# First head pair re-ordered on every engine, and norm and gate work moved behind the second maxima

## The chip, the cores and the metric

The kernel runs on the 8 NeuronCores of one Trainium2 chip. Every core has two of the 16 batches and does the same work; nothing is exchanged. The time is the device time of the slowest core, in microseconds (us).

## The reference

```python
def reference(x, W_qkv, W_o, Wr, Wi, Wo):          # x: 16 x 512 x 128, fp32
    x = x + 0.5 * ffn(layernorm(x))                # first expert layer
    x = x + attention(layernorm(x))                # 16 heads of 64, causal, rotary on 32 of 64
    x = x + 0.5 * ffn(layernorm(x))                # second expert layer

def ffn(x):                                        # 8 experts, the best 2 per token, no nonlinearity
    probs = softmax(x @ Wr); topk_p, topk_i = top_k(probs, 2)
    return sum over the chosen e of topk_p[e] * (x @ Wi[e] @ Wo[e])
```

Since an expert is two linear maps, the kernel multiplies Wi[e] and Wo[e] once into M. Each large fp32 product is made of three: high times high, high times low and low times high, where a factor is split into a rounded high part and the rest (W_hi and W_lo, M_hi and M_lo, xT_hi and xT_lo).

## The kernel before, in words

Heads are worked in pairs, 8 pairs p per batch and two batches b per core. TensorE (PE), ScalarE (ACT), VectorE (DVE) and GpSimd (POOL) each have an order of their own, written out by hand in a prologue, a body over the pairs, and an epilogue; semaphores tie them together. The prologue does the first norm, the router and the expert layer of batch 0, then the attention norm, and the Q and K products of pairs 0 and 1. The expert layers and norms of the other batch are woven into the pairs by tables: `EXTRAS` (PE, ACT, DVE and POOL, by pair and slot), `VECTOR` (what DVE does in places a to f: S is norm statistics, A norm application, G ranking of experts, P gates) and `ROUTE_EXP`.

A pair's scores come in three units (`UNITS`): unit 0 is the fourth 128-row tile of queries, unit 1 the third and the first, unit 2 the second, each for two heads. A unit passes through these steps: scores on PE (L487) into one of five banks that rotate (`UNIT_BANKS` = 0, 1, 2, 5, 6), maxima with the causal mask on DVE (L1053), exponentials on ACT (L729), turning by transposes on PE into the same bank (L501), copy out on ACT (L741, `copy_pt`). The scores of unit 2 wait for the first copy of unit 0 of the same pair, for its bank. Unit 2 is turned in the next pair, where also the product with the values (L518) into bank 7, the spread of the denominators (L529) and the normalisation (DVE, L1078) take place. Within a pair p, PE also makes Q and K of pair p + 2 (L466, L467, L470); DVE rotates each by a product with the cosines (L1012) and a shuffle (L1013), and POOL finishes it with a product (L1218) and a sum (L1222). The first pair's are turned by a routine of its own, `first_pair` (L1019 to L1040), with ACT's raw copy of Q (L789) and POOL's product (L1310). Values are made in 8 pieces V0 to V7 (L378 to L380), copied out by ACT (L719).

All products other than scores go through two shared banks, 3 and 4, in turn. `whole_order` lists them in the order in which PE makes them, and class `Banks` gives each a bank, and the reader (ACT or DVE) of the unit two places before as what it waits for. POOL makes W_lo in six pieces (`lower_weights`, L1287) once ACT has made W_hi; all of them come in its prologue, the last five between the attention norm and L1310. Piece 1 (counted from 0) is what V0 to V3 need, piece 2 what pairs 2 and 3 need, piece 3 V4 to V7, piece 4 pairs 4 and 5, piece 5 pairs 6 and 7. `keep_warm` (L385) multiplies zeros.

Names of the steps: a pair's body on DVE runs maxima of unit 0, place a, rotation of Q, place b, maxima of unit 1, rotation of K, places c and d, maxima of unit 2, normalisation, place e, inversion of the denominators (L1063, L1066). The pair 1 of the second batch has in place b the application of a norm (L882), its pair 5 gates (L932 to L953); in the first batch pair 2 has gates and pair 5 norm statistics (L865 to L875) there. POOL's reciprocal root for a norm is L1209.

## Time and profile before

| | us |
|---|---|
| median of 3 runs (lowest, highest) | 277.85 (277.73, 278.11) |
| the profiled execution | 278.04 |
| its spans, core 0 to 7 | 274.1, 274.4, 274.4, 272.6, 275.9, 274.4, 273.6, 274.6 |
| granted TensorE clock, core 4 | 0.944 |
| busy on core 4: PE, DVE, ACT, POOL | 244.9, 186.5, 159.1, 125.7 |

The profile is of core 4, the slowest. Its times count from the first instruction. A granted clock of 1.00 is the higher of TensorE's two levels, 0.50 the lower. In the timeline and the chain, a matmul's end is modelled, so the distance between starts is the better measure. In brackets stands the idle time before an instruction and what ended it.

### The profile page before, as it was taken

Reading aid. Unit: us, or ns where it says so; the run is one execution under the profiler, and the core shown is the slowest. Engines: PE = TensorE matmul, PEld = TensorE weight load, DVE = VectorE, ACT = ScalarE, POOL = GpSimd, SP = SyncE. Lnnn points to the kernel's source line nnn. Section 1 sums busy time; section 2 is a strip of 40 time slices with the busy share of each in tenths; the row PEclk is TensorE's granted clock in tenths of the full one; section 3 lists DMA queues with packets and bytes.
Section 4 is the critical chain, followed back from the end, with each engine's and each line's share of the span. In section 5 each row is a group of like instructions: output and inputs, shape, how many; then the busy total and the mean of one; then the engine's idle time right before and its main releaser. Section 6 shows DMA issues by size and latency. Waiting matters only on the chain.

```text
span 275.9 us, 4431 instructions; the slowest of 8 cores (272.6 to 275.9 us)
## 1 busy us (share of the span) xinstructions
PE 244.9 (89%) x1405; PEld 163.9 (59%) x1405; DVE 186.5 (68%) x625; ACT 159.1 (58%) x488; POOL 125.7 (46%) x124
## 2 busy tenths in 40 slices
PE   8995767989969999989999995998999969999990
PEld 6784424646545767655766663754758635677860
DVE  2796664476879686878666469487585964751596
ACT  1354025556756738286668763776865378681723
POOL 3054953077156669664370605352633330404375
PEclk9999865699999999999999999799999979999997
DMA  6980000000000000000000000000000000000001
GB/s 126 308 277 1 0 0 1 0 0 2 1 0 4 0 0 2 2 0 2 0 0 2 1 2 1 0 0 2 0 1 2 0 0 2 1 1 2 0 27 49
DMA packets 4326, 5.69 MB, mean 21 GB/s; under 512 B 592, under 2 KB 2896, under 8 KB 4176
## 3 DMA queue, kind: packets, MB, share of 16 engines
q1 hardware_dynamic: 3744, 5.22, 6.7%
q10 hardware_dynamic: 560, 0.20, 0.3%
q8 instruction: 11, 0.18, 0.3%
q14 instruction: 11, 0.09, 0.1%
HBM read 4.89 MB, written 0.52 MB: 20 GB/s over the span
## 4 chain that ended last, share of the span: by engine, by line
PE 63%; DVE 15%; ACT 9%; POOL 5%; issue 5%; DMA 2%; SPq 0%; DVEq 0%; POOLq 0%; ACTq 0%
PE banks L487 14%; PE banks L501 12%; PE banks L518 10%; ACT probs L729 5%; PE banks L549 5%; PE banks L378 4%; PE banks L380 3%; PE banks L379 3%; DVE probs L1053 3%; PE banks L466 2%; POOL W_lo L1287 2%; ACT probsT L741 2%; DMA probsT<-in_L_ffn_Wo_dram 2%; PE banks L385 2%; DVE rot L1013 2%
## 5 line engine op out<-in xcount | busy, mean ns | idle before, releaser
L729 ACT ACTIVATE probs<-probs,negmax 128x512 f32<-128x512 f32 (+3 forms) x128 | 70.5, 553 | 41.9 <-DVE negmax L1053 41.9
L1053 DVE CUSTOM_DVE_ANT_0 probs<-banks,causal 128x512 f32<-128x512 f32 (+3 forms) x128 | 56.2, 486 | 45.6 <-PE banks L487 45.6
L1218 POOL TENSOR_TENSOR rot<-rot,tables 128x512 f32<-128x512 f32 x30 | 38.3, 1278 | 76.8 <-DVE rot L1013 76.0
L741 ACT ACTIVATE probsT<-banks 128x512 f32<-128x512 f32 (+3 forms) x128 | 47.3, 431 | 31.1 <-PE banks L501 31.0
L487 PE MATMUL banks<-rot 64*128 64x512 f32 (+3 forms) x256 | 50.2, 491 | 14.0 <-ACT probsT L741 11.9
L501 PEld LDWEIGHTS banks<-ident,probs 128*128 128x128 f32 x320 | 37.1, 147 | 20.9 <-issue 18.0
L501 PE MATMUL banks<-ident,probs 128*128 128x128 f32 x320 | 49.4, 292 | 0.0
L487 PEld LDWEIGHTS banks<-rot 64*128 64x128 f32 x256 | 21.6, 193 | 31.9 <-ACT probsT L741 18.3
L1222 POOL TENSOR_TENSOR rot<-rot 128x512 f32<-128x512 f32 x30 | 38.7, 1291 | 2.4
L518 PE MATMUL banks<-probsT,V 128*64 128x512 f32 (+3 forms) x256 | 38.0, 439 | 0.1
L518 PEld LDWEIGHTS banks<-probsT,V 128*64 128x64 f32 x256 | 16.9, 136 | 22.5 <-issue 19.6
L729 ACT ACTIVATION_READ_ACCUMULATOR probs<-probs,negmax 128x1 f32 x128 | 24.1, 189 | 0.0
L1236 POOL TENSOR_TENSOR Z<-Z 128x512 f32<-128x512 f32 x8 | 10.7, 1336 | 27.2 <-DVE Z L969 25.8
L1012 DVE TENSOR_TENSOR rot<-banks,tables 128x512 f32<-128x512 f32 x30 | 20.6, 686 | 3.0 <-PE banks L470 3.0
L385 PE MATMUL banks<-zeros 128*128 128x512 f32 x69 | 21.0, 456 | 1.3 <-POOL zeros L1292 1.3
L1013 DVE STREAM_SHUFFLE rot<-banks 128x512 f32<-128x512 f32 x30 | 22.0, 734 | 0.0
L385 PEld LDWEIGHTS banks<-zeros 128*128 128x128 f32 x69 | 14.9, 223 | 4.7 <-POOL zeros L1292 1.3
L1209 POOL TENSOR_TENSOR rstd<-var_eps,minus_half 128x4 f32<-128x4 f32 x6 | 6.1, 1020 | 24.6 <-DVE var_eps L875 24.5
L466 PE MATMUL banks<-xT_hi,W_hi 128*128 128x512 f32 x32 | 15.9, 497 | 1.6 <-issue 1.3
L549 PE MATMUL banks<-WoT,OT 128*128 128x128 f32 x128 | 15.7, 276 | 0.0
L549 PEld LDWEIGHTS banks<-WoT,OT 128*128 128x128 f32 x128 | 15.1, 192 | 0.4 <-issue 0.2
L378 PE MATMUL banks<-M_hi,xT_hi 128*128 128x512 f32 x32 | 14.0, 438 | 0.5 <-DVE xT_lo L896 0.5
(100 smaller groups left out, 349.5 us busy)
## 6 DMA issues: line engine op xcount, KB each, us to landing
wn<-in_L_attn_W_qkv_dram SPq DMA_DIRECT2D x1, 1024.0 KB, 7.7
probsT<-in_L_ffn_Wi_dram SPq DMA_DIRECT2D x2, 256.0 KB, 5.1
probsT<-in_L_ffn_Wo_dram SPq DMA_DIRECT2D x2, 256.0 KB, 5.7
wn<-in_L_attn_W_qkv_dram SPq DMA_DIRECT2D x1, 512.0 KB, 10.8
WoT<-in_L_attn_W_o_dram SPq DMA_DIRECT2D x1, 512.0 KB, 11.1
tables<-in_cos_q_dram SPq DMA_DIRECT2D x1, 256.0 KB, 8.1
tables<-in_sin_q_dram SPq DMA_DIRECT2D x1, 256.0 KB, 8.4
tables<-in_cos_k_dram SPq DMA_DIRECT2D x1, 256.0 KB, 8.6
```

The lines of the kernel that those rows point to most:

```text
L378: pe.matmul(o, l_hi, r_hi, start=True, stop=False)
L385: pe.matmul(o, zeros[:, 0:P], zeros[:, :], start=True, stop=True)
L487: mm = pe.matmul(unit_bank(pair, u, a)[:, at:at + n], rot[OWN[a], r, 0, q], rot[OWN[a], r, 2, 0:n], start=(i == UNITS[u][0]), stop=(i == U ...
L501: mm = pe.transpose(unit_bank(pair, u, a)[:, to:to + P], probs[:, a, at:at + P], ident[:, :])
L518: mm = pe.matmul(banks[a * DK:(a + 1) * DK, O_BANK, j * P:S], V[:, j, hd * DK:(hd + 1) * DK], probsT[:, a, j, j * P:S], start=(j == 0), st ...
L549: mm = pe.matmul(o[:, i * P:(i + 1) * P], OT[:, p, i * P:(i + 1) * P], WoT[:, p, :], start=(p == pairs[0] and (i == 0 or last and i == QT ...
L729: ex = act.activation(probs[:, a, cols], probs[:, a, cols], ACT.Exp, scale=-1.0, bias=negmax[:, a, i:i + 1], accum_out=den[:, p % 2, i, a: ...
L741: cp = act.activation(probsT[:, a, 0:i + 1, i * P:(i + 1) * P], of.rearrange("p (j c) -> p j c", c=P), ACT.Copy)
L1013: dve.stream_shuffle(rot[:, r, n + 1, :], o, mask=swap).then_inc(shared_read_dve, 1)
L1053: mx = dve.tensor_tensor_reduce(probs[:, a, cols], unit_bank(pair, u, a)[:, at:at + (i + 1) * P], causal[:, S - (i + 1) * P:S], -1.0, 3e38 ...
L1218: pool.tensor_tensor(rot[:, r, n + 1, :], rot[:, r, n + 1, :], tables[:, n + 1, :], ALU.mult).then_inc(sin_done, 1)
L1222: pool.tensor_tensor(rot[:, r, n, :], rot[:, r, n, :], rot[:, r, n + 1, :], ALU.add).then_inc(qk_sum, 1)
```

## The change

The prologue's order of products becomes K0, Q0, K1, V0, V1, Q1, V2, ahead of the first scores; K1 goes to bank 6, V0 and V2 to bank 7, which are idle then, and the rest alternates between banks 3 and 4 as before. Four zero matmuls follow. In pair 0 the scores of unit 1 follow those of unit 0 at once, and V3 comes after them. The scores of unit 2 of pair 0 wait for the reader of bank 6. POOL makes W_lo's piece 1 in the prologue, pieces 2 and 3 in pair 0, 4 in pair 1, 5 in pair 2. In every pair, place b moves behind the maxima of unit 1 and the rotation of K on DVE, and behind the sum of K on POOL; the router's exponentials on ACT move ahead of those of unit 0.

```diff
+WARM_SCORES = 4
 FIRST_VALUES = {
-    'mid': [('V', 0, 0), ('V', 0, 1)],
-    'end': [('V', 0, 2)],
-    'late': [('V', 0, 3)],
+    'mid': [('V', 0, 3)],
 }
-PROLOGUE = [("T1", 0, 0), ("L1", 0, 0), ("T", 0, 0), ("K", 0, 0), ("Q", 0, 0), ("K", 0, 1), ("Q", 0, 1)]
+PROLOGUE = [("T1", 0, 0), ("L1", 0, 0), ("T", 0, 0), ("K", 0, 0), ("Q", 0, 0), ("K", 0, 1), ("V", 0, 0), ("V", 0, 1),
+            ("Q", 0, 1), ("V", 0, 2)]
+SHARED_BANKS = [3, 4]
+ELSEWHERE = {("K", 0, 1): 6, ("V", 0, 0): 7, ("V", 0, 2): 7}
+LOWER_WEIGHTS = {0: (2, 3), 1: (4,), 2: (5,)}
...
     def bank(self, *unit):
-        return self.place(*unit) % 2
+        if unit in ELSEWHERE:
+            return ELSEWHERE[unit]
+        alternating = [u for u in self.units if u not in ELSEWHERE]
+        return SHARED_BANKS[alternating.index(unit) % 2]
 
     def free(self, kind, b, shift, index=0):
-        n = self.place(kind, b, shift, index)
-        if n < 2:
+        unit = (kind, b + shift, index)
+        same = [u for u in self.units[:self.units.index(unit)] if self.bank(*u) == self.bank(*unit)]
+        if not same:
             return None
-        k, bb, i = self.units[n - 2]
-        who = reader_of((k, bb, i))
-        return who, self.read[who](k, bb, 0, i)
+        who = reader_of(same[-1])
+        return who, self.read[who](same[-1][0], same[-1][1], 0, same[-1][2])
...
@@ TensorE, scores
                             pe.wait_ge(pt_copied, taken_before + 1)
+                        if pair == 0 and u == 2:
+                            pe.wait_ge(shared_read_dve, shared.read["dve"]("K", 0, 0, 1))
@@ TensorE, prologue
                         project(0, 0, 0, ("K", "Q"), WARM_PARTS)
-                        project(0, 0, 1, ("K", "Q"))
+                        project(0, 0, 1, ("K",))
+                        values(0, 0, 0)
+                        values(0, 0, 1)
+                        project(0, 0, 1, ("Q",))
+                        values(0, 0, 2)
+                        keep_warm(banks[:, UNIT_BANKS[3], :], WARM_SCORES)
@@ TensorE, body
                                     project(b, nsh, pn, ("Q",))
-                            run(extras(p, "mid", first, last), b)
+                                run(extras(p, "mid", first, last), b)
                             scores(b, p, 1)
-                            if started:
+                            if not started:
+                                run(extras(p, "mid", first, last), b)
+                            else:
@@ ScalarE, prologue and body
                         act.activation(rot[:, 0, 0, :], bank_of("Q", 0, 0, 0), ACT.Copy).then_inc(first_raw, 1)
+                        for j in range(3):
+                            values(0, 0, j, True)
...
+                            route_exps(b, p, "mid", first, last)
                             exps(b, p, 0)
-                            route_exps(b, p, "mid", first, last)
@@ VectorE, body
                             run(extras(p, "mid", first, last), b)
-                            own(b, p, "b", first, last)
                             maxima(b, p, 1)
                             if started and more:
                                 rotate(b, nsh, pn, 2)
+                            own(b, p, "b", first, last)
                             own(b, p, "c", first, last)
@@ GpSimd, prologue and body
-                        for n in range(1, len(W_PIECES)):
-                            lower_weights(n)
+                        lower_weights(1)
...
                             run(extras(p, "mid", first, last), b)
-                            roots(b, p, "b", first, last)
                             if started and more:
                                 sum_rotated(b, nsh, pn, 2)
-                            roots(b, p, "cd", first, last)
+                            for n in LOWER_WEIGHTS.get(p, ()) if first else ():
+                                lower_weights(n)
+                            roots(b, p, "bcd", first, last)
```

Left out are the places that ask for a bank by its new name, and the wait of the expert layers at the edges, which now finds by its bank which product has to wait for the router's logits to be read.

## Rows read from the trace of the kernel before

**Rows 1.** The page: granted PE clock in forty slices, and the chain by engine.

```profile
PEclk9999865699999999999999999799999979999997
...
PE 63%; DVE 15%; ACT 9%; POOL 5%; issue 5%; DMA 2%; SPq 0%; DVEq 0%; POOLq 0%; ACTq 0%
```

**Rows 2.** Chain of waits, 35 to 60 us (columns: start us, us, what).

```profile
35.28 0.70 DVE rot L1040
...
36.12 1.67 PE banks L487 x4
...
42.12 2.06 PE banks L487 x8
...
47.58 1.22 PE banks L487 x4
...
56.08 0.74 DVE rot L1013
...
57.52 0.25 PE banks L378
...
58.24 1.06 PE banks L487 x4
```

**Rows 3.** Timeline, 31 to 45 us: start, us, engine, line, operation, count, idle before.

```profile
31.06 0.60 ACT L789 ACTIVATE rot<-banks 128x512 f32<-128x512 f32 x1 [3.58 <-PE banks L470]
...
32.90 1.16 DVE L1032 TENSOR_TENSOR rot<-rot 128x512 f32<-128x512 f32 x1
...
44.16 0.56 DVE L1053 CUSTOM_DVE_ANT_0 probs<-banks,causal 128x384 f32<-128x384 f32 x1 [3.74 <-PE banks L487]
```

**Rows 4.** Windows: stretch, length, busy PE, PEld, DVE, ACT, POOL, granted clock, DMA.

```profile
34.00:36.00 2.00, 0.00 (x0) 0.00 (x0) 1.43 (x4) 0.00 (x0) 1.18 (x1) 1.00 0.00 0
...
172.00:176.00 4.00, 3.41 (x14) 2.64 (x15) 2.01 (x7) 3.44 (x11) 2.54 (x2) 0.64 0.00 2
```

**Rows 5.** Timeline of core 3, the fastest: its second pair's first scores.

```profile
55.28 1.13 PE L487 MATMUL banks<-rot 64*128 64x512 f32 x4
```

**Rows 6.** Timeline, 75 to 85 us: third pair of the first batch.

```profile
76.43 1.28 POOL L1222 TENSOR_TENSOR rot<-rot 128x512 f32<-128x512 f32 x1
76.44 1.31 DVE L948 TENSOR_TENSOR chosen<-expo,taken 128x32 f32<-128x32 f32 x1
...
78.00 0.56 DVE L1053 CUSTOM_DVE_ANT_0 probs<-banks,causal 128x384 f32<-128x384 f32 x1
...
81.42 0.70 PE L487 MATMUL banks<-rot 64*128 64x256 f32 x4 [2.34 <-ACT probsT L741]
...
84.48 0.70 PE L487 MATMUL banks<-rot 64*128 64x512 f32 x2
```

**Rows 7.** Timeline, 120 us: sixth pair of the first batch.

```profile
120.39 0.70 PE L487 MATMUL banks<-rot 64*128 64x256 f32 x4 [0.43 <-ACT probsT L741]
```

**Rows 8.** Timeline, 166 to 178 us: second pair of the second batch.

```profile
166.09 3.17 DVE L882 TENSOR_SCALAR xn<-X,meanvar,rstd 128x128 f32<-128x128 f32 x4
...
169.19 0.54 DVE L1053 CUSTOM_DVE_ANT_0 probs<-banks,causal 128x384 f32<-128x384 f32 x1
...
172.59 0.74 PE L487 MATMUL banks<-rot 64*128 64x256 f32 x4 [3.44 <-ACT probsT L741]
...
173.36 0.42 DVE L1053 CUSTOM_DVE_ANT_0 probs<-banks,causal 128x256 f32<-128x256 f32 x1 [1.47 <-PE banks L487]
...
174.83 0.64 ACT L741 ACTIVATE probsT<-banks 128x384 f32<-128x384 f32 x2
...
177.65 1.13 PE L487 MATMUL banks<-rot 64*128 64x512 f32 x4
```

**Rows 9.** Timeline, 218 to 227 us: sixth pair of the second batch.

```profile
218.35 0.19 DVE L948 TENSOR_TENSOR chosen<-expo,taken 128x32 f32<-128x32 f32 x1
...
219.65 0.55 DVE L1053 CUSTOM_DVE_ANT_0 probs<-banks,causal 128x384 f32<-128x384 f32 x1
...
226.30 1.82 PE L487 MATMUL banks<-rot 64*128 64x512 f32 x4
```

More of the change, by code:

```diff
@@ L168, in __init__ @@
         self.read = {who: Counts([u for u in units if reader_of(u) == who]) for who in ("act", "dve")}
-    def place(self, kind, b, shift, index=0):
-        return self.ready.at[(kind, b + shift, index)] - 1
     def bank(self, *unit):
-        return self.place(*unit) % 2
+        if unit in ELSEWHERE:
+            return ELSEWHERE[unit]
+        alternating = [u for u in self.units if u not in ELSEWHERE]
+        return SHARED_BANKS[alternating.index(unit) % 2]
     def free(self, kind, b, shift, index=0):
-        n = self.place(kind, b, shift, index)
-        if n < 2:
-            return None
-        k, bb, i = self.units[n - 2]
-        who = reader_of((k, bb, i))
-        return who, self.read[who](k, bb, 0, i)
+        unit = (kind, b + shift, index)
+        same = [u for u in self.units[:self.units.index(unit)] if self.bank(*u) == self.bank(*unit)]
+        if not same:
+            return None
+        who = reader_of(same[-1])
+        return who, self.read[who](same[-1][0], same[-1][1], 0, same[-1][2])
 def build(nc, x, w_qkv, w_o, w_r, w_i, w_out, cos_q, sin_q, cos_k, sin_k, ident_d, rank_d, mask_d, out):
@@ L317, in build @@
                 asem(n) for n in ("pv_ready", "inv_done", "wide_done", "o_done"))
-            SHARED_BANK, O_BANK = 3, 7
+            O_BANK = 7
             tokens = x.rearrange("b (t p) d -> p (b t) d", p=P)
@@ L373, in claim @@
                             pe.wait_ge(shared_read_act if free[0] == "act" else shared_read_dve, free[1])
-                        return banks[:, SHARED_BANK + shared.bank(*unit), :]
+                        return banks[:, shared.bank(unit[0], unit[1] + unit[2], unit[3] if len(unit) > 3 else 0), :]
                     def split_product(o, l_hi, l_lo, r_hi, r_lo):
@@ L416, in edge_experts @@
                             u = 2 * t + c
-                            if u == 2 * QT - 1:
+                            if EDGE_BANK[u] == shared.bank("L" + w, b, 0):
                                 pe.wait_ge(shared_read_act, shared.read["act"]("L" + w, b, 0))
@@ L547, in out_project @@
                                 elif last and i == 0:
-                                    o = banks[:, SHARED_BANK + shared.bank("O", b, sh, part), :]
+                                    o = banks[:, shared.bank("O", b + sh, part), :]
                                 mm = pe.matmul(o[:, i * P:(i + 1) * P], OT[:, p, i * P:(i + 1) * P], WoT[:, p, :],
@@ L582, in prologue @@
                         pe.wait_ge(padded, 1)
-                        keep_warm(banks[:, SHARED_BANK, :], WARM_START)
+                        keep_warm(banks[:, SHARED_BANKS[0], :], WARM_START)
                         products(0)
@@ L659, in bank_of @@
                         act.wait_ge(shared_ready, shared.ready(*unit))
-                        return banks[:, SHARED_BANK + shared.bank(*unit), :]
+                        return banks[:, shared.bank(unit[0], unit[1] + unit[2], unit[3] if len(unit) > 3 else 0), :]
                     def high(w, b, sh):
@@ L831, in bank_of @@
                         dve.wait_ge(shared_ready, shared.ready(*unit))
-                        return banks[:, SHARED_BANK + shared.bank(*unit), :]
+                        return banks[:, shared.bank(unit[0], unit[1] + unit[2], unit[3] if len(unit) > 3 else 0), :]
                     def tile_stats(b, i):
@@ L1094, in finish_attention @@
                         dve.wait_ge(half_projected, 1)
-                        o = banks[:, SHARED_BANK + shared.bank("O", b, 0, p // 2), early]
+                        o = banks[:, shared.bank("O", b, p // 2), early]
                         dve.tensor_tensor(x_early, o.rearrange("p (t d) -> p t d", d=D), x_early, ALU.add).then_inc(half_added, 1)
```

## The prediction

> **What bounds the kernel now.** I read the spans of the cores first, then the page, the chain of waits, the timeline around each hole in that chain, and the windows with the granted clock. The profiled execution took 278.04 us for a slowest span of 275.9 us (core 4), so 2.1 us lie around the span; its time is 0.2 us over the median of 277.85. The chain is 63% PE and 15% DVE [rows 1]: in most of the 16 head pairs PE is hardly without work, and such a pair takes about 12.0 us (from the second pair's start to the fourth's, less pair 2's hole: (84.48 - 58.24 - 2.34) / 2 [rows 2, 6]). Time can only be won where the chain leaves PE. Two kinds of such places touch this change.
>
> The first is the first pair. PE is idle for all of 34 to 36 us [rows 4], and then its granted clock is at the lower of its two levels (1.2 instead of 2.4 GHz) for slices 6 to 8 of the page, roughly 36.5 to 53.5 us on this core [rows 1]. There the scores are waited for: scores of unit 0 start at 36.12, of unit 1 at 42.12 behind two value products that wait for banks, of unit 2 at 47.58, and the second pair starts at 58.24 by the chain [rows 2], 58.17 by the timeline. The other kind is norm or gate work on DVE between the rotation of Q and the maxima of unit 1. It holds those maxima, and through ScalarE's exponentials and the copy that frees a bank, PE's scores of unit 2: PE idles 2.34 us in pair 2 of the first batch [rows 6], 0.43 in pair 5 [rows 7], 3.44 in pair 1 of the second batch [rows 8].
>
> **The first pair, part by part.** The product of Q0 ends near 31.02, since ScalarE's raw copy starts at 31.06 and ends at 31.66 [rows 3]. A product is three matmuls 0.23 to 0.24 apart at full clock, 0.72 from the first to what follows [rows 2]. Behind Q0, PE now runs K1, V0, V1, Q1, V2 almost without a wait: K1, V0 and V2 have banks 6 and 7, V1 needs K0 read (31.75), Q1 needs Q0 read (32.98), V2 needs ScalarE's copy of V0 (about 33.3). That is 5 x 0.70 from 30.87, so 34.45, and four zero matmuls of 0.23 bring it to 35.4.
> Meanwhile POOL has four weight pieces of about 1.4 us each fewer before its product for Q0; before, this product ran from 33.45 to 35.18. It can start at 31.7 and be done at 33.0. On DVE, L1032 took 1.16 us beside POOL's work [rows 3] where the like L1040 takes 0.70 [rows 2]; I expect about 0.7. So L1040 starts near 34.3 instead of 35.28 and ends near 35.0, and the first scores start at 35.4, PE's own end, instead of 36.12. The five products thus cost nothing before the scores except the last 0.4, which is the four zero matmuls; if one bank wait were longer they would be late by that wait, at most the 1.6 us that POOL's product took from its start to L1040 before.
> At full clock scores of a unit take 1.06 [rows 2]. Unit 1 follows at once, at 36.5 instead of 42.12. DVE rotates K1 (two instructions, 1.25; such a rotation ended at 56.82 [rows 2]) until 36.2, has the maxima of unit 0 from 36.55 to 37.9 and rotates Q1 until 39.15. Then the maxima of unit 1 start, 39.15 against 44.16 [rows 3]: 5.0 us earlier. From there to the scores of unit 2 it took 3.42 (44.16 to 47.58), all ScalarE, so they start at 42.6. The new wait ahead of them, for K1 out of bank 6, was over at 36.2; queued behind it are all later PE instructions, and none waits.
> POOL: product for Q0 to 33.0; sum of K1 36.3 to 38.9; sum of Q1 39.25 to 41.9; two weight pieces to 44.7; then the reciprocal root (1.02) to 45.7. Value product V4 waits for the second piece. PE is done with unit 2 and the first turning near 43.9, so V4 starts at 44.75 and about 0.8 us of PE is lost. V4 takes 0.70 or, at the lower clock, some 1.3 (unit 0's scores of 1.06 [rows 2] took 1.82 there [rows 9]); then a turning, then Q2 from about 47.0. DVE rotates Q2 and K2 when they are ready, 48.4 to 51.0; the norm's transposes need the bank of Q2 and V5 that of K2, so V5 starts at 51.05 and the second pair at 51.8. Since V3 is no longer in this tail, these two rotations (2 x 1.25) are what is late next. Against 58.17 this is 6.4 us.
> I take less for the kernel. The clock will fall again: between 39.2 and 42.6 PE has nothing, and 34 to 36 was such a hole and was followed by the lower level. When it falls and returns differs by core; core 3, the fastest, starts its second pair at 55.28 [rows 5] against 58.17, and this 2.9 us is the spread of the spans (272.6 to 275.9). An unlucky core will have the lower clock until 52 or so, and start its pair at 52.4 with a part of it slow. I take 5.3 for the slowest core. Bounds: 2.3, where the lower clock lasts into the second pair (three more microseconds), and 7.0, where no core loses the clock.
>
> **Work behind the second maxima.** In each place I take the undelayed start of the maxima of unit 1, and then what the moved work does to the maxima of unit 2, for it is now in front of those, and behind it on DVE are also the normalisation of the pair before and the inversion.
> The moved work is slow because of POOL. A gate step of 0.19 us [rows 9] took 1.31 when POOL's sum of 1.28 began with it [rows 6], and the four applications of the norm took 3.17 us [rows 8]. It used to meet POOL's work for Q; behind the rotation of K it meets POOL's work for K, again two instructions. It is the same stall in another place, with another cover: there ScalarE is at the exponentials of unit 1.
> - Second batch, pair 1: maxima of unit 1 at 166.15 instead of 169.19, and unit 2 scored at 169.65 instead of 172.59. The norm work runs 168.9 to 172.0, so unit 2's maxima start at 172.0, 1.35 earlier than 173.36. From those maxima to the end of the first copy took 2.1 (173.36 to 175.47) [rows 8]; with a value copy and a turning, 1.1, the next pair starts at 175.2 instead of 177.65. Gain 2.4, bounds 1.35 and 3.4, the lower clock of 172 to 176 (0.64 on the mean [rows 4]) being saved in the last.
> - Second batch, pair 5: maxima of unit 1 at 216.85 instead of 219.65 [rows 9], gates behind K until about 222.7, next pair 2.1 later at 224.8 instead of 226.30. Its first scores took 1.82 at the lower clock [rows 9] against 1.06; with the clock kept 0.7 more. Gain 2.2, bounds 1.1 and 2.8.
> - First batch, pair 2: maxima of unit 1 at 74.95 instead of 78.00 [rows 6]. The gates start at 77.65 and meet three POOL instructions, the two sums of K (to 80.4) and weight piece 5 (to 81.8), which is new there. If each holds one step, unit 2's maxima start at 82.0 and the next pair at 84.05; if one gap lets two steps through, as L948 got through in 0.19 us at 218.35 [rows 9], at 80.7 and 82.8. Against 84.48 [rows 6] this is 0.4 or 1.7. I take 0.9, nearer the first, for both steps of rows 6 were held.
> - First batch, pair 5: at most PE's idle 0.43 [rows 7]; the norm's root now follows the sum of K, and its application starts where it did. I take 0.3, lower bound 0.
> Weight piece 4 lies behind POOL's sums in pair 1, whose results are needed a pair later: no cost; with that cover gone 1.3. The exponentials of the router move ahead of unit 0's, 0.2 us of ScalarE before a wait: nothing.
> The Trainium skill (SBUF — State Buffer, "Who interferes with whom") calls the port pair that VectorE and GpSimd share an exclusive lock: a VectorE instruction with two SBUF inputs waits out a whole GpSimd instruction. The held steps of rows 6 agree. Applied strictly to pair 2 with its third POOL instruction, that rule speaks against the move and gives the 0.4; the passage at 218.35 allows the 1.7, which would be 0.8 more than in my sum.
>
> **Sum.** 5.3 + 0.9 + 0.3 + 2.4 + 2.2 = 11.1; 278.04 - 11.1 = 266.9 us.
>
> **Rivals.**
> *The moved work holds the second unit.* All four places pay only what unit 2's maxima gain: 0.4 + 0 + 1.35 + 1.1 = 2.85. For it speaks that POOL's K sums follow the K rotation as closely as the Q sums did; against it that ScalarE is busy then and PE has the value products. 278.04 - 5.3 - 2.85 = 269.9.
> *The clock stays down into the second pair.* The first pair pays 2.3 and the rest 5.8: 269.9 as well. For it: PE waits for V4 and again for the two rotations, and core 4 stayed low for 17 us before. Against it: from V4 to K2 PE is busy without a break.
> *Everything hides.* No clock loss in pair 0 (7.0), gates through the gaps (1.7 + 0.4 + 3.4 + 2.8): 15.3, so 262.7.
> *Slower.* The lower clock holds from 43 us through pairs 1 and 2. A PE-bound pair of 12 us then costs some 8 more, an estimate from unit 0's scores of 1.82 against 1.06 [rows 2, 9]. Two pairs: 278.04 - 11.1 + 16 = 283. It decides against the change from about one and a half such pairs; one alone gives 275.
> *The change doesn't do what it says.* If the five products end late, the first scores are not earlier and unit 1 comes 1.6 later: 268.5, inside the range and in the forecast.
>
> **How the numbers follow.** Forecast 266.9 with 0.57; moved work holds 0.15 and clock into pair 1 0.12, both 269.9; everything hides 0.09; slower 0.04; one slow pair that just cancels 0.03. The range 263.0 to 271.0 leaves out half of the best case, the two last and the tails of the two at 269.9. This kernel's runs tell 0.2% apart. Faster by more: 0.93; within: 0.02; slower: 0.05, which takes in a little of the cancelling case.
>
> **What would show it.** Right: scores of unit 1 within 1.2 us of unit 0; scores of unit 2 near 42.6; V4 starting just after the second weight piece in pair 0; the second pair near 52; in the second batch, pair 1, maxima of unit 1 at once behind Q's shuffle and L882 at some 3 us behind K's. Wrong: first scores later than 36.1; the granted clock low at 55 us; PE idle before the scores of unit 2 as long as now; or a new wait of the tail, which I take to move as a block because it hangs on the last pair alone.

## The result and the profile after

| | kernel before | changed kernel |
|---|---|---|
| time, median of 4 executions each | 277.89 us (277.73 to 278.11) | 283.06 us (282.27 to 284.05) |
| ratio, 95% interval | | 1.0197 [1.017, 1.0225] |
| profiled execution, its slowest span | 278.04, 275.9 us | 282.96, 281.1 us |
| granted clock of the chain's core, slices 9 to 25 of the page | 0.9 or more [rows 1] | 0.8 to 0.9 |

Slower by 5.2 us where 266.9 was forecast. The page of the changed kernel (granted clock, chain by engine):

```profile
PEclk9997786888888888888888888888999999999997
...
PE 77%; DVE 10%; POOL 4%; ACT 3%; issue 3%; DMA 2%; SPq 0%; DVEq 0%; POOLq 0%; ACTq 0%
```

PE's share of the chain rose from 63% [rows 1] to 77%, though the change adds only four zero matmuls to PE. The clock row shows why: in slices 8 to 28, from 49 to 197 us, it stands at 8. The spans of two of the eight cores with their mean clock, the shortest and the longest:

```profile
core 2: 278.2 us, clock 0.881
...
core 6: 281.1 us, clock 0.871
```

It is so on all eight: 0.871 to 0.881, spans 278.2 to 281.1. The windows of core 6 (stretch, length, busy PE, PEld, DVE, ACT, POOL with counts, granted clock, DMA share, GB/s):

```profile
34.00:36.00 2.00, 2.00 (x11) 1.54 (x9) 1.97 (x5) 1.16 (x2) 0.00 (x0) 1.00 0.03 8
36.00:38.00 2.00, 2.00 (x10) 0.98 (x10) 1.45 (x4) 0.04 (x1) 0.74 (x1) 0.85 0.00 0
...
190.00:194.00 4.00, 4.00 (x29) 2.64 (x26) 0.96 (x4) 2.75 (x9) 3.65 (x3) 0.81 0.00 0
194.00:196.00 2.00, 1.16 (x8) 0.88 (x8) 1.75 (x7) 1.54 (x7) 0.00 (x0) 0.81 0.00 0
196.00:198.00 2.00, 1.77 (x9) 1.04 (x10) 0.84 (x2) 0.83 (x4) 0.00 (x0) 0.96 0.00 0
198.00:202.00 4.00, 4.00 (x22) 2.00 (x23) 4.00 (x18) 3.10 (x11) 1.71 (x2) 1.00 0.02 4
```

The granted clock falls to 0.81 behind the first products (by cores at 34.5 to 36.4 us), is at 0.50 for 3.4 to 6.8 us of the first pair (from 41.5 us on the first core, until 50.0 on the last), then at 0.81 again, and comes back to 1.00 at 193.5 to 196.5 us. 0.81 is neither of the two levels of which the prediction spoke. On every core the return lies beside the first wait of PE that is longer than 1 us since the first pair, 1.07 us on most cores. This is the one of core 6:

```profile
196.23 1.16 PE L495 MATMUL banks<-rot 64*128 64x512 f32 x4 [1.07 <-ACT probsT L756]
```

Neighbouring cores (0 and 1, 2 and 3, 4 and 5, 6 and 7) fall and return together, within 0.25 us, and the return is 0.1 to 0.6 us behind the end of this wait on the earlier of the two, even where the other has not begun its own. In each pair of cores one such return was traced, and waits of 0.6 us before it did not bring it; that the wait is the cause is not shown. Of the other three executions of this first measurement one (284.05) had all cores low; in 283.17 the cores 2 to 5 kept a mean clock of 0.976 to 0.983 and had spans of 260.8 to 263.8, and in 282.27 cores 6 and 7 had 0.971 and 0.976 and spans of 262.4 and 263.3, while the others were low at 278 to 281. One kernel, one execution, and some 18 to 20 us between its cores: that was the first sign that the work itself had become shorter, and that 283 us was the price of a clock.

In what follows an execution is called low where some of its cores show this 0.81 for a long part; the medians count it, the ratios leave it out, except in the first measurement, where no other execution was had.

### The profile page after: what moved, and what is told of

It reads as the page before. It is cut to its first block, busy times and chain, and to the rows that moved or that the text cites. A ratio compares the mean times of both kernels' runs of the same rounds, so it can differ in the third digit from the quotient of the medians.

```text
span 281.1 us, 4438 instructions; the slowest of 8 cores (278.2 to 281.1 us)
## 1 busy us (share of the span) xinstructions
PE 258.9 (92%) x1409; PEld 173.8 (62%) x1409; DVE 186.2 (66%) x625; ACT 160.2 (57%) x488; POOL 125.1 (44%) x124
## 4 chain that ended last, share of the span: by engine, by line
PE 77%; DVE 10%; POOL 4%; ACT 3%; issue 3%; DMA 2%; SPq 0%; DVEq 0%; POOLq 0%; ACTq 0%
PE banks L495 17%; PE banks L526 14%; PE banks L509 14%; PE banks L557 6%; PE banks L471 4%; PE banks L383 4%; PE banks L385 3%; PE banks L384 3%; PE banks L390 3%; PE banks L472 3%; PE banks L475 3%; PE banks L537 2%; DMA probsT<-in_L_ffn_Wo_dram 2%; DVE X L1005 1%; DVE probs L1070 1%
## 5 line engine op out<-in xcount | busy, mean ns | idle before, releaser
L756 ACT ACTIVATE probsT<-banks 128x512 f32<-128x512 f32 (+3 forms) x128 | 47.9, 433 | 45.8 <-PE banks L509 45.8
L495 PE MATMUL banks<-rot 64*128 64x512 f32 (+3 forms) x256 | 53.1, 518 | 5.9 <-ACT probsT L756 5.9
L509 PEld LDWEIGHTS banks<-ident,probs 128*128 128x128 f32 x320 | 38.9, 151 | 22.6 <-issue 20.3
L509 PE MATMUL banks<-ident,probs 128*128 128x128 f32 x320 | 51.7, 303 | 0.0
L526 PE MATMUL banks<-probsT,V 128*64 128x512 f32 (+3 forms) x256 | 42.8, 482 | 0.1
L495 PEld LDWEIGHTS banks<-rot 64*128 64x128 f32 x256 | 23.0, 205 | 24.6 <-issue 13.0
L526 PEld LDWEIGHTS banks<-probsT,V 128*64 128x64 f32 x256 | 18.4, 148 | 25.9 <-issue 22.5
L557 PE MATMUL banks<-WoT,OT 128*128 128x128 f32 x128 | 17.1, 292 | 0.0
L471 PE MATMUL banks<-xT_hi,W_hi 128*128 128x512 f32 x32 | 17.1, 533 | 0.0
L557 PEld LDWEIGHTS banks<-WoT,OT 128*128 128x128 f32 x128 | 16.5, 207 | 0.3 <-issue 0.2
```

Source lines behind the costliest of these rows:

```text
L471: pe.matmul(o, W_hi[:, w, cols], xT_hi[""][:, :], start=True, stop=False)
L495: mm = pe.matmul(unit_bank(pair, u, a)[:, at:at + n], rot[OWN[a], r, 0, q], rot[OWN[a], r, 2, 0:n], start=(i == UNITS[u][0]), stop=(i == U ...
L509: mm = pe.transpose(unit_bank(pair, u, a)[:, to:to + P], probs[:, a, at:at + P], ident[:, :])
L526: mm = pe.matmul(banks[a * DK:(a + 1) * DK, O_BANK, j * P:S], V[:, j, hd * DK:(hd + 1) * DK], probsT[:, a, j, j * P:S], start=(j == 0), st ...
L557: mm = pe.matmul(o[:, i * P:(i + 1) * P], OT[:, p, i * P:(i + 1) * P], WoT[:, p, :], start=(p == pairs[0] and (i == 0 or last and i == QT ...
L756: cp = act.activation(probsT[:, a, 0:i + 1, i * P:(i + 1) * P], of.rearrange("p (j c) -> p j c", c=P), ACT.Copy)
```

## The experiments

All kernels compute the whole of the reference; where matmuls are added their result is used by nothing.

### Each half alone

Kernel e1: the kernel before with only the moved norm and gate work.

```diff
-own(b, p, "b", first, last)
 maxima(b, p, 1)
 if started and more: rotate(b, nsh, pn, 2)
+own(b, p, "b", first, last)
...
+route_exps(b, p, "mid", first, last)
 exps(b, p, 0)
-route_exps(b, p, "mid", first, last)
...
-roots(b, p, "b", first, last)
 if started and more: sum_rotated(b, nsh, pn, 2)
-roots(b, p, "cd", first, last)
+roots(b, p, "bcd", first, last)
```

> The kernel before with only the second part of the change: place b behind the second maxima and K's rotation (VectorE and GpSimd), the router's exponentials ahead of unit 0's. The changed kernel ran with a granted clock of 0.81 on every core of the profiled execution from about 35 to 195 us. Theory B (the burst of products ahead of the first scores brings the clock down): the clock stays at 1.00 here apart from the falls of before, and the time is 278 less the 5.8 us of my four places, 272 (269 to 275). Theory N (the moved norm work brings it down): 0.81 shows here too and the time is above 280.

Kernel e2: the changed kernel with these lines put back, so that the first pair's change stands alone.

> The changed kernel with place b and the router's exponentials put back: only the first pair is changed. Theory B: 0.81 for some 160 us as in the changed kernel, time 283 to 287. Theory N: no 0.81, time 278 - 5.3 = 272.7.

Kernel e3: the changed kernel without its four zero matmuls.

```diff
-WARM_SCORES = 4
+WARM_SCORES = 0
```

> The changed kernel without the four zero matmuls. Theory Z (they close the gap between products and scores, and this unbroken stretch brings the clock down): 1.00, time 266 to 267. Theory B (the products themselves, whose operands are real data): still 0.81 from about 35 us on most cores, time 282 to 284.

Kernel e4: the changed kernel with the values behind the scores of unit 1.

```diff
 FIRST_VALUES = {
-    'mid': [('V', 0, 3)],
+    'mid': [('V', 0, 0), ('V', 0, 1), ('V', 0, 2), ('V', 0, 3)],
...
-project(0, 0, 1, ("K",))
-values(0, 0, 0)
-values(0, 0, 1)
-project(0, 0, 1, ("Q",))
-values(0, 0, 2)
+project(0, 0, 1, ("K", "Q"))
```

Left out are the same change in `PROLOGUE` and ScalarE's copies of the three values, which go with them. K1 and Q1 stay ahead of the first scores.

> The changed kernel with V0, V1 and V2 behind the scores of unit 1 in pair 0, so that only K1 and Q1 lie between Q0 and the first scores. Theory B: 2.1 us of products less in the stretch before 35 us, so the clock stays at 1.00 after the first pair; unit 2's scores move little, since ScalarE's chain sets them, time 266 to 269. Rival (any dense stretch near 35 to 40 us does it, also scores of both units followed by values): 0.81 again, 282 to 284.

The kernel before took 277.93 beside these four, and no execution was low (4 of each kernel, 7 of the kernel before):

| kernel | median us (range) | ratio, 95% |
|---|---|---|
| e1, norm work alone | 272.70 (272.61 to 273.02) | 0.9823 [0.9801, 0.9846] |
| e2, first pair alone | 273.24 (273.11 to 273.52) | 0.9842 [0.9819, 0.9865] |
| e3, no zeros | 267.71 (266.90 to 267.76) | 0.9642 [0.9617, 0.9668] |
| e4, values after | 265.88 (265.20 to 266.27) | 0.9573 [0.9547, 0.9599] |

Each half gains what the prediction's terms give it, 5.2 and 4.7 us against 5.8 and 5.3. Together that is 9.9, and e3, which has both, gained 10.2. So neither half loses anything while the clock is granted. The theory that the burst of products brings the low clock asked for 283 us or so in e2 and e3, and none of their eight executions was low. Why the first measurement was slow these runs don't tell, since the whole change did not run beside them unaltered.

### The changed kernel again, and what fills PE ahead of the scores

Kernel e5 is the changed kernel, unaltered. In e6 its four zero matmuls are four real ones:

```diff
-keep_warm(banks[:, UNIT_BANKS[3], :], WARM_SCORES)
+for _ in range(WARM_SCORES):
+    pe.matmul(banks[:, UNIT_BANKS[3], :], W_hi[:, 0, 0:P], xT_hi[""][:, :], start=True, stop=True)
```

e7 is e4 without zeros; e8 is e3 once more.

> The changed kernel, unaltered, beside its variants on the same chip; none of the four variants before showed a granted clock of 0.81. Theory C (only the full combination of products, zero matmuls and moved work crosses the limit): 0.81 from 35 us on most cores, 282 to 284. Theory K (it lies with the chip or its condition on that day, not in the kernel alone): granted clock 1.00 and 267 to 269, one of both levels mixed between runs if it is near its limit.

> The changed kernel with four matmuls on W_hi and xT_hi in the place of the four on zeros (their result is not used and is written over by the scores). Same length, same instructions, real data. If the limit is on what the operands toggle, it falls to 0.81 here at least as often as in the changed kernel, 282 to 286. If the clock depends on PE's busy time alone, the time equals the changed kernel's within 1 us.

> Values behind the scores of unit 1, as in the fourth run, and no zero matmuls either. If the zeros are what keeps the clock at 1.00 through pair 0 there, the clock falls again near 41 us and the time is 267 to 269; if the products and scores alone are dense enough it stays at 265.9.

> The changed kernel without the zero matmuls once more, now beside the unaltered one. Theory Z or C: 1.00 here and 267.7, while the unaltered kernel has 0.81 and 283. Theory K: both at 1.00 within 1 us of each other, or both at 0.81 in part of the runs.

| kernel | median us (range) | ratio, 95% | low |
|---|---|---|---|
| before | 277.75 (277.25 to 279.15) | | 0 of 11 |
| e5, changed kernel | 267.04 (266.55 to 282.68) | 0.9609 [0.9585, 0.9633] | 1 of 6 |
| e6, four real | 266.37 (266.18 to 266.72) | 0.9583 [0.9560, 0.9607] | 0 of 4 |
| e7, values after, no zeros | 267.07 (266.69 to 267.24) | 0.9605 [0.9582, 0.9629] | 0 of 4 |
| e8, no zeros | 274.51 (266.05 to 284.72) | none | 2 of 4 |

The changed kernel takes 267.0 us, 0.1 from the forecast, in five executions, and in the sixth, with cores 6 and 7 low, 282.7. In e8 the values lie in two heaps, 266.05 and 266.73 against 282.28 and 284.72, so its median describes neither. The zeros are not what brings the low clock, since it comes without them.

### More work ahead of the scores

The next theory: a long dense stretch at the place of the first scores is the trigger, and real operands weigh more than zeros. e9 has 16 of the real matmuls in the changed kernel, e10 16 zero ones, e11 is e4 again, e12 is the kernel before with 16 real ones:

```diff
 project(0, 0, 1, ("K", "Q"))
+for _ in range(16):
+    pe.matmul(banks[:, UNIT_BANKS[3], :], W_hi[:, 0, 0:P], xT_hi[""][:, :], start=True, stop=True)
```

> The changed kernel with 16 matmuls on real data (W_hi by xT_hi, result unused) in the place of its four on zeros: the dense stretch before the first scores grows by 12 x 0.23 = 2.8 us. So far 0.81 came in the changed kernel's four executions of the first measurement and in 1 of its 6 later ones, in 2 of 8 without zeros, in none of 4 with four real matmuls, in none of 22 of the kernel before. If the length of this dense stretch on real data decides, 0.81 shows in most executions here; the others take 267 + up to 2.8. If it does not decide, 0.81 stays as rare as in the second measurement (at most 1 in 6).

> The same length with zeros. If data decide, no more 0.81 than in the changed kernel (0 or 1 of 6) and up to 269.8 us; if the busy time alone decides, as often as with 16 real ones.

> The best version so far, values behind the scores of unit 1, once more: 265.9 (265.2 to 266.6), with no execution at 0.81 if a shorter stretch of products ahead of the first scores keeps it under the limit; if its 0 of 4 was luck, one or two of six at 282.

> The kernel before with 16 matmuls on real data behind Q1, so that its PE is busy from 33 us to the first scores. If a dense stretch on real data before the scores is all it takes, 0.81 shows in part of the executions here too, at 290 or more; if what follows (scores of unit 1 at once, values, turnings) has to be dense as well, none does, and the time is 278 plus 1 to 2 us for the later scores, less what the kept clock gives back, 275 to 280.

| kernel | median us (range) | ratio, 95% | low |
|---|---|---|---|
| before | 277.58 (276.93 to 290.64) | | 1 of 17 |
| e9, sixteen real | 270.97 (268.36 to 271.60) | 0.9745 [0.9710, 0.9781] | 0 of 6 |
| e10, sixteen zeros | 269.03 (268.70 to 269.80) | 0.9708 [0.9690, 0.9726] | 0 of 5 |
| e11, values after | 266.48 (265.75 to 267.10) | 0.9604 [0.9585, 0.9624] | 0 of 4 |
| e12, before with sixteen real | 277.74 (276.90 to 287.02) | 1.0006 [0.9989, 1.0022] | 1 of 13 |

The theory finds no support. Four times the work in the same place brought no low execution in eleven, with either kind of operand. And the kernel before has them too: 290.64, cores 0 to 3 at 0.864 to 0.881. But a short form of it came with the real operands: in the profiled execution of e9, of 268.88 us, 0.81 stands on cores 2 and 3 behind the sixteen matmuls, at 38.4 and 38.6 us, for 7 and 8 us, and is over by 54 us. Core 2:

```profile
34.00:38.00 4.00, 4.00 (x18) 2.88 (x18) 1.14 (x3) 0.46 (x1) 2.57 (x2) 1.00 0.00 0
38.00:42.00 4.00, 3.86 (x23) 2.46 (x19) 3.20 (x12) 2.01 (x5) 0.49 (x1) 0.83 0.01 2
```

In e10, with zeros, no core has it there. This is one profiled execution of each, too few to say that operands matter, or that they don't.

In e12 the profiled execution, 277.74, shows the 0.81 where no edit of mine reaches, ahead of the first pair. Windows of its core 0:

```profile
12.00:16.00 4.00, 4.00 (x21) 3.27 (x20) 3.83 (x16) 1.35 (x3) 0.59 (x1) 1.00 0.99 315
16.00:20.00 4.00, 4.00 (x18) 3.27 (x17) 4.00 (x15) 3.32 (x14) 2.66 (x5) 0.95 0.76 255
20.00:24.00 4.00, 3.35 (x13) 2.40 (x11) 3.36 (x20) 3.51 (x9) 1.86 (x3) 0.81 0.01 3
28.00:32.00 4.00, 3.46 (x10) 2.44 (x9) 1.81 (x5) 0.60 (x1) 3.71 (x3) 0.61 0.00 0
34.00:38.00 4.00, 4.00 (x19) 3.02 (x19) 2.71 (x7) 0.00 (x0) 1.87 (x2) 1.00 0.00 0
```

0.81 is there at 20 to 24 us, in the prologue, and gone at 34. The other three profiled executions of this chip (e9, e10, e11) have it too, on the same four cores, 0 to 3, from 18 or 19 us, in one stretch of 15 us or in two of 3 to 9 us, and so do those of e13 and e14, for 4 us. None of the other profiled executions has it there. So this clock is bound neither to the changed kernel nor to its first pair, and how often it comes goes by the chip too, or by its state at the time.

### How often

Repeats of the changed kernel (e13, e16, e17) and of the version with the values after (e14, e18), with one new edit, e15: e4 with the moved work one step later still, on VectorE alone. e13 and e14 ran on the chip of e5 to e8, e15 and e16 on another, e17 and e18 on a third.

```diff
 rotate(b, nsh, pn, 2)
-own(b, p, "b", first, last)
 own(b, p, "c", first, last)
 own(b, p, "d", first, last)
 maxima(b, p, 2)
+own(b, p, "b", first, last)
```

> The changed kernel a third time, where the job lands on another chip. 0.81 has come in all 4 executions of the first measurement, in 1 of 6 of the second, in none of 6 with 16 real matmuls on a third chip, and there once in 17 for the kernel before. If the chip decides how often, its count here may be anything but those executions at 1.00 take 267. If the first count was luck and the rate is about one in six everywhere, one or none here.

> Values behind the scores of unit 1, on the same chip in turn with the changed kernel. So far at 1.00 in all of 8 executions. If the order of the first pair's products decides, it stays at 265.9 to 266.5 also where the changed kernel falls to 0.81. If only the chip decides, both fall in like shares.

> Values behind the scores of unit 1, and place b on VectorE one step later still, behind the maxima of unit 2. In the changed kernel at 1.00 the applications of the norm (3.33 us) hold unit 2's maxima in pair 1 of the second batch, from 161.3, where the scores are there, to 162.99, and the gates in the two other pairs from about 72.9 to 73.5 and 211.6 to 212.5. If they are what the next pair waits for, up to 1.7 + 0.6 + 0.9 = 3.2 us less than the version without this, 263 to 265. If PE's other work (values, the turning of the norm, a bank's copy) ends as late, under 1 us less, 265.5 to 266.3; if the norm's turning or the normalisation now waits for the moved work, more than 266.5.

> The changed kernel a fourth time. Executions at 1.00 take 267; the count of those at 0.81 over 160 us stands at 4 of 4, 1 of 6 and 0 of 5 in its three measurements. If the chip decides, it may be high or nil here, and the untouched kernel before beside it shows such executions too if it is high.

> The changed kernel a fifth time, in turn with the version of the next run and the kernel before. Executions with cores at 0.81 for 160 us so far: 8 of 21, against 2 of 59 for the kernel before (four chips) and 0 of 17 for the version of the next run. If the burst of products ahead of the scores matters, one to four of six here.

> Values behind the scores of unit 1. At 1.00 it takes 265.9 to 266.5. If the burst ahead of the scores matters, no execution or one at 0.81 while the changed kernel has more; if dense work after the scores does it as well, like shares (its near relative, with place b one step later, had one of 5).

| kernel | median us (range) | ratio, 95% | low | before beside it |
|---|---|---|---|---|
| e13, changed | 266.26 (265.38 to 266.95) | 0.9605 [0.9579, 0.9632] | 0 of 5 | 277.33, 1 of 9 low |
| e14, values after | 266.25 (265.89 to 267.16) | 0.9599 [0.9576, 0.9621] | 0 of 5 | same |
| e15, b behind third | 266.81 (266.59 to 285.36) | 0.9606 [0.9581, 0.9630] | 1 of 5 | 277.43, 0 of 11 |
| e16, changed | 274.36 (266.31 to 283.21) | 0.9599 [0.9563, 0.9635] | 3 of 6 | same |
| e17, changed | 268.01 (265.84 to 293.71) | 0.9622 [0.9587, 0.9657] | 2 of 6 | 277.88, 0 of 11 |
| e18, values after | 266.72 (265.64 to 267.27) | 0.9591 [0.9566, 0.9616] | 0 of 4 | same |

Low cores came in whole pairs of neighbours: 6 and 7; 0 and 1; 4 to 7; 0 to 3; and in the first measurement 0, 1, 6 and 7, or 0 to 5, or all eight. The one low execution of the kernel before beside e13 took 300.99, cores 0 to 3 at a mean of 0.82. The two low ones of e17 took 292.86 and 293.71, with one pair of cores at a mean of 0.81 to 0.82 and spans of 291 to 292, and its neighbour pair at 0.89 to 0.90 and 276 to 277. So a low execution of the changed kernel took some 16 to 27 us more than one that was not low.

Counted over all measurements, the changed kernel was low in 10 of 27 executions (4 of 4, 1 of 6, 0 of 5, 3 of 6, 2 of 6), the kernel before in 2 of 70 (one more, 281.05 with four cores at 0.92 to 0.95, is not counted). In the four measurements in which both were repeated together, after the first, it is 6 of 23 against 1 of 42; by Fisher's exact test so uneven a split comes by chance in 6 of 1000 cases, if executions are taken as independent. That the change makes the low clock more frequent is therefore likely, and it doesn't hang on the first measurement. The chip alone doesn't decide: on one and the same chip the changed kernel was low in 1 of 6 (e5) and then in 0 of 5 (e13), and where it was low in 3 of 6 and 2 of 6 the kernel before beside it was low in none of 22. Which part of the change does it was not found: e1 and e2 were 0 of 4 each, e3 and e8 2 of 8, e6 0 of 4, e9 0 of 6, e10 0 of 5, the version with the values after (e4, e11, e14, e18) 0 of 17, its variants e7 0 of 4 and e15 1 of 5. Against the changed kernel on the same chip the values-after version stands at 0 of 9 to 2 of 11, which proves nothing; that it avoids the low clock is open.

## The prediction, point by point

**The step that failed** is the one on the clock: "its granted clock is at the lower of its two levels (1.2 instead of 2.4 GHz)", two levels and no other, with every term outside of the first pair priced at a granted clock that stays as the one profile of before had it. The term was zero and measured 16 us. That profile could not have shown it: none of its eight cores has any 0.81. The pairs 1 to 14 of the profiled execution, from the second pair's start to the last one's, took 243.11 - 53.11 = 190.0 us at mostly 0.81, and the same stretch of e13 took 225.65 - 52.01 = 173.6; the first pair took 16.85 against 16.90. So 16.4 us lie in the low stretch, and 283.06 - 266.26 = 16.8 is the difference of the medians. Twenty-six microseconds of either kernel, the changed kernel of the first measurement ahead:

```profile
84.00:110.00 26.00, 26.00 (x145) 17.48 (x142) 15.96 (x49) 14.04 (x45) 16.67 (x17) 0.81 0.00 1
```

And e13:

```profile
84.00:110.00 26.00, 26.00 (x165) 17.42 (x164) 20.58 (x63) 14.93 (x49) 18.54 (x21) 1.00 0.00 1
```

PE is busy for all of both stretches, with 145 matmuls in the one and 165 in the other. The two cores are not at the same work there, so the price is better read from the pairs' lengths. Numbered from 0 through both batches, pair 6 took 13.64 us where it takes 11.52 in e13, pair 7 13.92 for 11.97, pair 8 16.07 for 13.68: 1.16 to 1.18 times as long, where 1/0.81 would be 1.23. So in pairs where PE has no hole some three quarters of the lower clock are paid. Pair 9, the second of the second batch, where PE waits for other engines, took 14.39 for 14.48, and paid nothing.

The rival called Slower gave 283 and a place, "from 43 us through pairs 1 and 2", at the 1.2 GHz level. The number agrees with the result by chance. In the profiled execution the clock was at 0.81, from about 35 to 195 us, on all eight cores. Its chance of 0.04 rested on the 1.2 GHz level lasting through two pairs, which no run shows.

The Trainium skill (TensorE: Matmul & The Clock Gate, Part 1) describes a peak-current limit: 13/16 of the clock once three cores of one die run dense matmuls, within about 5 to 20 us, held while the load lasts, and not set off by all-zero operands. I overlooked it as a rival, and it was the one to name: 13/16 is 0.8125, the 0.81 of the windows, and PE was busy for 4.00 of 4.00 us from 28 to 32 us on all eight cores, some 7 us ahead of the onset. That it is held while the load lasts agrees with the first measurement, where it ended beside PE's first wait of over 1 us, 1.07 us. What the page says of operands neither e9 nor e10 settles. The runs differ from it in whether it acts, and on which cores. 17 of 27 executions of the changed kernel and 68 of 70 of the kernel before were not low, with the same work on eight cores, and two cores of a die alone were low in e5 and e16. Taken strictly the rule would have slowed both kernels alike, by an estimate of some 16 us or more each from the pairs above, and left the difference of 11 us.

**The kernel's own work came out at the forecast sum, its terms did not all.** Seventeen executions of the changed kernel that were not low took 265.4 to 268.7 us, with same-chip ratios of 0.960 to 0.962, 10.5 to 11.1 us: the sum was 11.1. That it fits so closely is in part luck, since terms were off by up to 1.6 us, to both sides. Term by term from e13 (profiled execution 265.38, span 263.6 on core 5, which has no 0.81), whose page has

```profile
PEclk9999797799999999999999999799999999999998
...
PE 62%; DVE 19%; ACT 5%; issue 5%; POOL 5%; DMA 2%; SPq 0%; DVEq 0%; POOLq 0%; ACTq 0%
```

PE has 62% of the chain, where it had 63% [rows 1], and the clock is under 0.9 in slice 5, ahead of the scores, in 7 and 8, the first pair, in 26 and in the last.

First pair (timeline of e13: start, us, engine, line, operation, count, idle before in brackets):

```profile
31.34 1.30 POOL L1326 TENSOR_TENSOR rot<-rot,tables 128x512 f32<-128x512 f32 x1 [3.99 <-ACT rot L804]
...
32.44 0.75 DVE L1049 TENSOR_TENSOR rot<-rot 128x512 f32<-128x512 f32 x1
...
34.09 1.09 PE L390 MATMUL banks<-zeros 128*128 128x512 f32 x4
...
35.11 2.00 PE L495 MATMUL banks<-rot 64*128 64x512 f32 x12
...
38.86 0.53 DVE L1070 CUSTOM_DVE_ANT_0 probs<-banks,causal 128x384 f32<-128x384 f32 x1
...
42.26 0.70 PE L495 MATMUL banks<-rot 64*128 64x256 f32 x4 [2.90 <-ACT probsT L756]
...
44.64 0.76 PE L383 MATMUL banks<-W_hi,xT_hi 128*128 128x512 f32 x1 [0.64 <-POOL W_lo L1304]
...
52.01 1.13 PE L495 MATMUL banks<-rot 64*128 64x512 f32 x4
```

The first scores come at 35.11 (forecast 35.4), units 0 and 1 in one run of twelve matmuls, maxima of unit 1 at 38.86 (39.15), scores of unit 2 at 42.26 (42.6), V4 at 44.64 behind the weight piece (44.75), second pair at 52.01 (51.8 to 52.4), against 36.12, 42.12, 44.16, 47.58 and 58.17 for all but V4 [rows 2, 3]. L1049 took 0.75 where POOL's work had made 1.16 of it [rows 3]. The pair and its earlier start are worth 58.17 - 52.01 = 6.2, near the 6.4 that the part by part account gave, though the clock did fall, to 0.50 from 42.9 to 49.7 us. The deduction to 5.3 for an unlucky core was too large; it leaned on a spread of the spans of 2.9 us, which was 275.9 - 272.6 = 3.3. Pair 1 gave another 0.7, which no term had, so that this place paid 6.9, against my upper bound of 7.0. It is not the clock, which was at 1.00 in pair 1 of either kernel (windows 56 to 64 us of the kernel before, 52 to 56 of e13). In the kernel before PE waits there, ahead of a Q product:

```profile
60.37 0.47 PE L466 MATMUL banks<-xT_hi,W_hi 128*128 128x512 f32 x1 [0.48 <-issue]
```

It starts 1.14 us behind the transposes before it, and in e13 the like product starts 0.42 behind them, without a wait. What held it the trace does not name.

Pair 2 of the first batch, gates:

```profile
70.84 1.27 POOL L1235 TENSOR_TENSOR rot<-rot,tables 128x512 f32<-128x512 f32 x1
70.85 1.32 DVE L958 TENSOR_TENSOR taken<-rank,rank_table 128x32 f32<-128x32 f32 x1
...
72.20 1.33 POOL L1239 TENSOR_TENSOR rot<-rot 128x512 f32<-128x512 f32 x1
72.20 0.19 DVE L965 TENSOR_TENSOR chosen<-expo,taken 128x32 f32<-128x32 f32 x1
...
72.50 1.08 DVE L970 TENSOR_TENSOR gate<-chosen,inv_total 128x32 f32<-128x32 f32 x1
...
73.50 0.41 DVE L1070 CUSTOM_DVE_ANT_0 probs<-banks,causal 128x256 f32<-128x256 f32 x1
...
75.73 0.70 PE L495 MATMUL banks<-rot 64*128 64x512 f32 x2 [0.48 <-ACT probsT L756]
```

Two steps are held until a POOL instruction ends, 1.32 and 1.08, and the one between them slips through in 0.19. That is the case that gave 1.7; the pair's length fell from 84.48 - 70.94 = 13.54 to 75.73 - 64.05 = 11.68, by 1.9, where 0.9 was taken. In e4 the same pair lasted 12.99, a gain of 0.55, near the 0.4, and there all three steps were held (1.31, 1.31 and 1.27). The second of them:

```profile
72.22 1.27 POOL L1232 TENSOR_TENSOR rot<-rot 128x512 f32<-128x512 f32 x1
72.22 1.31 DVE L958 TENSOR_TENSOR chosen<-expo,taken 128x32 f32<-128x32 f32 x1
```

Both outcomes exist, and what parts them is less than the trace shows: in both kernels the step and POOL's sum start at the same hundredth of a microsecond, and once the step takes 0.19 and the sum 1.33, once the step 1.31 and the sum 1.27. The Trainium skill (SBUF — State Buffer, "Who interferes with whom") has the shared port as an exclusive lock; the held rows agree, and so does the 0.19, if that step came first: the sum beside it is the longer one, 1.33. Pair 5 gained 0.16 (0.3 taken).

Second batch, pair 1:

```profile
159.74 3.33 DVE L899 TENSOR_SCALAR xn<-X,meanvar,rstd 128x128 f32<-128x128 f32 x4
...
160.52 0.70 PE L495 MATMUL banks<-rot 64*128 64x256 f32 x4 [0.29 <-ACT probsT L756]
...
162.99 0.41 DVE L1070 CUSTOM_DVE_ANT_0 probs<-banks,causal 128x256 f32<-128x256 f32 x1
...
165.61 1.03 PE L403 MATMUL banks<-ident,xn 128*128 128x128 f32 x4 [1.95 <-ACT V L734]
...
166.57 2.08 PE L495 MATMUL banks<-rot 64*128 64x512 f32 x4
```

The applications took 3.33 (3.17 before [rows 8]), the maxima of unit 2 start behind them at 162.99, and PE waits 1.95 ahead of the transposes. The pair itself is 16.64 - 14.48 = 2.2 shorter, but its follower is 1.2 longer, for the lower level now starts behind that wait, at 165.7, and falls into the follower. The windows of this stretch:

```profile
160.00:164.00 4.00, 3.37 (x21) 2.14 (x18) 4.00 (x9) 1.99 (x6) 2.57 (x3) 1.00 0.00 2
164.00:168.00 4.00, 2.39 (x8) 1.14 (x8) 1.67 (x4) 3.19 (x10) 0.00 (x0) 0.72 0.00 0
```

0.72 at 164 to 168, and the follower's first scores take 2.08 where 1.06 is the time at full clock [rows 2]. Net 0.95 for 2.4, below my bound of 1.35: I had moved a hole of PE and priced the lower level that comes behind it, in the next pair, at nothing. In e4, on whose core 5 the clock did not fall there, the same place gained 2.5.

Second batch, pair 5:

```profile
206.87 0.54 DVE L1070 CUSTOM_DVE_ANT_0 probs<-banks,causal 128x384 f32<-128x384 f32 x1
...
212.48 0.41 DVE L1070 CUSTOM_DVE_ANT_0 probs<-banks,causal 128x256 f32<-128x256 f32 x1
...
214.70 1.13 PE L495 MATMUL banks<-rot 64*128 64x512 f32 x4 [1.49 <-ACT probsT L756]
```

The next pair's first scores take 1.13 where they took 1.82 [rows 9]: the clock is kept. Pair 1.74 and follower 0.70 shorter, 2.4 for 2.2.

| term | forecast | e13 |
|---|---|---|
| first pair, its start, and pair 1 | 5.3 | 6.9 |
| pair 2 | 0.9 | 1.9 |
| pair 5 | 0.3 | 0.2 |
| second batch, pair 1 | 2.4 | 0.95 |
| second batch, pair 5 | 2.2 | 2.4 |
| sum | 11.1 | 12.3 |

12.3 is the difference of the two profiled spans (275.9 - 263.6); of this one execution. The misses have both signs.

**One step further** (e15). Behind the third maxima the work no longer holds them. Second batch, pair 1, in e15, whose lines stand 1 to 7 lower:

```profile
165.95 0.70 PE L494 MATMUL banks<-rot 64*128 64x256 f32 x4 [0.29 <-ACT probsT L751]
...
166.69 0.42 DVE L1063 CUSTOM_DVE_ANT_0 probs<-banks,causal 128x256 f32<-128x256 f32 x1 [1.42 <-PE banks L494]
...
167.38 1.64 DVE L892 TENSOR_SCALAR xn<-X,meanvar,rstd 128x128 f32<-128x128 f32 x4
...
169.91 1.13 PE L494 MATMUL banks<-rot 64*128 64x512 f32 x4
```

The applications are half as long, 1.64, and start behind the maxima, and the pair is 12.39 instead of 14.48 (14.11 in e4). But the norm of the first batch that feeds pair 6 is now late:

```profile
112.34 0.70 PE L494 MATMUL banks<-rot 64*128 64x256 f32 x4
...
115.40 1.02 POOL L1219 TENSOR_TENSOR rstd<-var_eps,minus_half 128x4 f32<-128x4 f32 x1 [1.84 <-DVE var_eps L885]
116.46 1.11 DVE L892 TENSOR_SCALAR xn<-X,meanvar,rstd 128x128 f32<-128x128 f32 x4 [0.59 <-POOL rstd L1219]
...
118.03 2.08 PE L494 MATMUL banks<-rot 64*128 64x512 f32 x4
```

The application waits for POOL's root, the root for DVE's statistics, and pair 6 opens at 118.03 with scores of 2.08 at the lower level. Against e13 pairs 3, 5 and 6 (numbered from 0) lost 0.8, 1.9 and 2.3 us, and pairs 2, 9, 10 and 13 won nearly as much. The ratio is 0.9606, and 0.9599 for the changed kernel beside it (e16): no difference. To leave the statistics where they were and to move only applications and gates wasn't tried.

**The best version** is the one with the values behind the scores of unit 1: 265.88, 266.48, 266.25 and 266.72 in four measurements, the changed kernel's time at 1.00 within what can be told (0.9599 against 0.9605 where they were run together), with no low execution in 17. The three value products packed ahead of the scores win nothing over it.

**What stays open**: what sets off the 0.81, why it came in four of four executions of the first measurement and then in none to three of five or six, what ends it, and why the changed kernel meets it more often.

## What to carry to other kernels

A sum made on one profiled execution holds at that execution's clock. For a kernel in which PE is busy nine tenths of the time, put the clock into the sum as a term of its own, priced from the pairs in which PE has no hole (1.16 to 1.18 times as long at 0.81, 16 us of 283 here), and judge a change by executions on several chips, read core by core, before a median of four.

Work taken out of one hole of PE's chain pays what the hole was, and holes in different pairs add up; where it is put, read two things: what POOL does in that moment, and whether the clock falls behind the hole that it makes there, which here took back half of what the move gained (1.2 of 2.2 us).

## What the runs showed of the hardware that was not expected

- A third level of the granted clock, 0.81 between 1.00 and the 0.50 level, for about 160 us in the first measurement, over the whole kernel by its mean (300.99 us, four cores at 0.82; 293 us, two cores at 0.81), or for 4 to 15 us in all ahead of the first pair (e9 to e14).
- It comes to neighbouring cores in pairs: two, four, six or eight of them, and in the first measurement's profile the two cores of each pair fall and return within 0.25 us of each other.
- It is not a property of one kernel: 2 of 70 executions of the kernel before, 10 of 27 of the changed one.
- A step of VectorE of 0.19 us that starts at the same hundredth of a microsecond as a sum on POOL may pass (e13) or be held for 1.31 us (e4).
